# Score maxima of a graph attention layer by key pairs and stored key differences

**Profiler page.** How to read it: one execution, slowest core, us unless ns; L and a number is a source line. 1 busy time by engine, 2 the same in 40 slices (tenths; PEclk the granted TensorE clock), 3 DMA queues, 4 the chain that set the end, 5 groups by cost and what they waited for, 6 DMA issues and landing times. The chain is left out here.

```text
span 2456.4 us, 37548 instructions
## 1 busy us (share of the span) xinstructions
PE 2179.5 (89%) x12769; PEld 939.0 (38%) x12770; DVE 1943.8 (79%) x1989; ACT 1208.2 (49%) x1655; POOL 350.6 (14%) x437
## 2 busy tenths in 40 slices
PE   5999999999588888888887988898888989699998
PEld 3555555567233333333333222222222222255554
DVE  7888887233499999999999999999999999543223
ACT  4777776467322222222220878787887878200000
POOL 2333332111000000000000001193020110310000
PEclk8999999999799999999999999999999999799999
DMA  0000000366500000000000544444444444100000
GB/s 21 0 0 0 0 0 22 113 226 236 177 7 10 7 7 7 10 7 7 7 10 21 131 112 120 111 122 115 118 115 108 122 112 116 36 1 1 1 9 18
DMA packets 266224, 145.17 MB, mean 59 GB/s; under 512 B 169667, under 2 KB 261081, under 8 KB 266098
## 3 DMA queue, kind: packets, MB, share of 16 engines
q1 hardware_dynamic: 265244, 143.02, 20.9%
q10 hardware_dynamic: 854, 0.42, 0.1%
HBM read 103.40 MB, written 39.97 MB: 58 GB/s over the span
## 5 line engine op out<-in xcount | busy, mean ns | idle before, releaser
L1263 DVE TENSOR_REDUCE max_mx<-ps 128x1 f32<-128x1536 f32 (+1 forms) x400 | 682.8, 1782 | 17.5 <-PE ps L1231 17.5
L1509 DVE SCALAR_TENSOR_TENSOR counts<-counts,att_a 128x1792 f32<-128x1792 f32 x263 | 532.2, 2072 | 24.5 <-ACT counts L1480 24.5
L1480 ACT ACTIVATE counts<-ps 128x896 f32<-128x896 f32 x526 | 453.9, 916 | 109.8 <-PE ps L1407 109.0
L1407 PE MATMUL ps<-att_q,att_k 99*128 99x448 bf16 x1400 | 335.1, 363 | 29.4 <-issue 25.0
L1231 PE MATMUL ps<-max_mask,max_far 128*128 128x512 bf16 x1400 | 333.1, 354 | 0.0
L1243 ACT ACTIVATE max_mask<-counts 128x1536 bf16<-128x1536 bf16 (+1 forms) x50 | 75.5, 1509 | 513.3 <-PE ps L1231 501.7
L478 ACT ACTIVATE counts<-ps 128x899 f32 x261 | 247.2, 947 | 99.5 <-PE ps L426 99.5
L1416 PE MATMUL ps<-counts,att_v 128*32 128x448 f32 x2104 | 255.4, 557 | 45.2 <-DVE counts L1509 15.4
L1407 PEld LDWEIGHTS ps<-att_q,att_k 99*128 99x128 bf16 x1400 | 109.8, 98 | 354.4 <-issue 169.9
L422 PE MATMUL ps<-hot 128*128 128x192 bf16 (+1 forms) x523 | 232.3, 460 | 6.3 <-DVE hot L331 6.3
L1225 PE MATMUL ps<-counts,max_q 96*128 96x512 bf16 (+1 forms) x700 | 169.0, 358 | 70.1 <-DVE max_mx L1263 41.9
(11 more groups left out here) (210 smaller groups left out, 2424.2 us busy)
## 6 DMA issues: line engine op xcount, KB each, us to landing
att_k<-keys SPq DMA_DIRECT2D x175, 198.0 KB
att_v<-values SPq DMA_DIRECT2D x175, 128.0 KB
counts_turned<-counts SPq DMA_DIRECT2D x25, 784.0 KB, 4.7
att_a<-counts_turned SPq DMA_DIRECT2D x175, 112.0 KB
max_q<-queries SPq DMA_DIRECT2D x25, 192.0 KB, 3.0
att_q<-queries SPq DMA_DIRECT2D x24, 173.2 KB
queries<-fl_cuts SPq DMA_DIRECT2D x24, 128.0 KB
keys<-fl_cuts SPq DMA_DIRECT2D x24, 128.0 KB
```

The source lines that it names most:

```text
L1263: v.tensor_reduce(mx[b % 2][:, h, part:part + 1], halves[n % 2][:, 0:hi - lo], axis=AX.X, op=ALU.max)\
L1407: last = nc.tensor.matmul(m.bank[2 * (n % NS) + z][:, 0:CW], k[i][:, 2 * h + z, :], q[:, 2 * h + z, :], start=True, stop=True)
L1480: nc.scalar.activation(e[n % NE][:, :, :], m.ps[:, 2 * (n % NS):2 * (n % NS) + 2, 0:CW], ACT.Exp).then_inc(exped, 1)
L1509: v.scalar_tensor_tensor(w, w, 1.0, a[i % DG][:, :].unsqueeze(1).to_broadcast([P, 4, CW]), op0=ALU.min, op1=ALU.mult).then_inc(weighed, 1)
```

**Starting point.**

| what | value |
|---|---|
| median of 3 runs | 2459.38 us (2458.54 to 2459.58) |
| span of the profiled execution | 2456.4 us (its own time was not recorded apart from the span) |
| busy in it: PE, DVE, ACT, POOL | 2179.5, 1943.8, 1208.2, 350.6 us |
| mean granted TensorE clock | 0.972 of full speed |
| first and last maximum of `score_maxima` start at | 649.3 and 1341.4 us |

**Computes.**

```python
Q = jax.nn.relu(x @ query_kernel + query_bias)[row]
K = jax.nn.relu(x @ key_kernel + key_bias)[col]
...
att = jnp.sum(Qh * Kh, axis=-1)
smax = jax.ops.segment_max(att, row, num_segments=num_nodes)
sexp = jnp.exp(att - smax[row])
alpha = sexp / jax.ops.segment_sum(sexp, row, num_segments=num_nodes)[row]
```

**Patch.** The columns of a part are split into pairs of halves, a and b. For six of the eight heads TensorE makes two half-width products: one with the stored differences of the keys (a - b), and one with the keys of b. To each it adds a mask product, now with -1 on the diagonal and a finite bound from the largest query and key. ScalarE takes relu of the first into SBUF, and VectorE adds the second to it and takes the maximum in one instruction of half the width, since max(a, b) = b + relu(a - b). The other two heads get no mask product: VectorE subtracts the mask and takes the maximum in one instruction, one for each half. GpSimd makes the two half masks and their difference; ScalarE sums the degrees in place. `first_layer` makes, cuts and stores the key differences, and computes the bound. The semaphores of `edge_tables` are given back, and the attention's clip constant is another.

```diff
-PARTS = ((0, 1536), (1536, NP))
-FAR = -1.0e30
+PAIR_W = (256, 256, 256, 256, 192, 192, 160)
+PAIR_AT = tuple(sum(PAIR_W[:c]) for c in range(len(PAIR_W) + 1))
+PAIRS = PAIR_AT[-1]
+PARTS = ((0, PAIR_AT[3]), (PAIR_AT[3], PAIRS))
+PAIRED = 6
+FINITE = 1.0e30
+ALONE_AFTER = (1, 3)
...
+            def store_gaps(p):
+                sp.wait_ge(gap_cut, p + 1)
+                for g in range(NX):
+                    sp.dma_start(kd[g * HD:(g + 1) * HD, :, PAIR_AT[p]:PAIR_AT[p + 1]].rearrange("r h n -> h r n"),
+                                 gap_cuts[:, K_PIECES[g], 0:PAIR_W[p]]).then_inc(gap_stored, 16)
...
+            pe.wait_ge(topped, 3)
+            pe.wait_ge(x1_copied, NCH)
+            nc.tensor.matmul(bank_x[:, 0:1], all_ones, bound[:, 2:3], start=True, stop=True).then_inc(bounded, 1)
...
+            def split_gap(n):
+                cs.link(v.tensor_copy(gap_cuts[:, 0, 0:n], gap[:, 0:n]))
+                cs.link(v.tensor_tensor(gap[:, 0:n], gap[:, 0:n], gap_cuts[:, 0, 0:n], op=ALU.subtract))
+                cs.link(v.tensor_copy(gap_cuts[:, 1, 0:n], gap[:, 0:n]))
+                v.tensor_tensor(gap_cuts[:, 2, 0:n], gap[:, 0:n], gap_cuts[:, 1, 0:n], op=ALU.subtract).then_inc(gap_cut, 1)
...
+                        v.tensor_reduce(tops[:, 1, p:p + 1], qk[1][:, 0:n], axis=AX.X, op=ALU.max).then_inc(topped_by_chunk, 1)
+                        v.wait_ge(v_made, p + 1)
+                        w2 = PAIR_W[p]
+                        v.tensor_tensor(gap[:, 0:w2], qk[1][0:PR, 0:w2], qk[1][0:PR, w2:2 * w2], op=ALU.subtract)\
+                         .then_inc(gap_made, 1)
+                        v.wait_ge(gap_made, p + 1)
...
+                        split_gap(PAIR_W[p])
+            v.wait_ge(topped_by_chunk, 2 * NCH)
+            ts = Steps(v, topped)
+            v.wait_ge(xr_used, NCH)
+            ts.done(v.memset(all_ones, 1.0))
+            ts.link(v.tensor_reduce(bound[:, 0:2], tops[:, :, :], axis=AX.X, op=ALU.max))
+            ts.link(v.tensor_tensor(bound[:, 2:3], bound[:, 0:1], bound[:, 1:2], op=ALU.mult))
+            v.wait_ge(bounded, 1)
+            v.tensor_single_scalar(m.limit[:, :], bank_x[:, 0:1], 2.0, op=ALU.mult)
...
+        far_b = [sb2(f"far_b{i}", [P, PW], BF16) for i in range(2)]
+        far_a = [sb2(f"far_a{i}", [P, PW], BF16) for i in range(2)]
+        rise_a = sb2("rise", [P, PW], F32)
+        pads = m.at[:, :, NP:ND].bitcast(F32)
...
+        lows = [m.ps[:, 4 * i:4 * i + 2, :].rearrange("p k n -> p (k n)") for i in range(2)]
+        highs = [m.ps[:, 4 * i + 2:4 * i + 4, :].rearrange("p k n -> p (k n)") for i in range(2)]
+        NR = NPT * SB
+        alone = list(range(PAIRED, HH))
+        order = [(0, h) for h in alone]
+        for r in range(NR):
+            for h in range(PAIRED):
+                order.append((r, h))
+                if h in ALONE_AFTER and r + 1 < NR:
+                    order.append((r + 1, alone[ALONE_AFTER.index(h)]))
...
-            pe.wait_ge(far_ready, 1)
-            for b in range(SB):
-                pe.wait_ge(q_loaded[b % 2], 16 * (b // 2 + 1))
-                for part, (lo, hi) in enumerate(PARTS):
-                    for h in range(HH):
-                        n = per * b + HH * part + h
-                        if n in (0, 1, 5):
-                            pe.wait_ge(head_loaded[(h + 3) // 4], (16, 64, 48)[(h + 3) // 4])
-                        if n >= 2:
-                            pe.wait_ge(maxed, n - 1)
-                        for col in range(lo, hi, 512):
-                            w = min(512, hi - col)
-                            nc.tensor.matmul(halves[n % 2][:, col - lo:col - lo + w], q[b % 2][:, h, :],
-                                             kk[h][:, col:col + w], start=True, stop=False)
-                        if h == 0:
-                            pe.wait_ge(masked, NPT * b + part + 1)
-                        for col in range(lo, hi, 512):
-                            w = min(512, hi - col)
-                            last = nc.tensor.matmul(halves[n % 2][:, col - lo:col - lo + w], far[:, :],
-                                                    mask[(NPT * b + part) % NM][:, col - lo:col - lo + w],
-                                                    start=False, stop=True)
-                        last.then_inc(scored, 1)
+            def columns(w):
+                return [(c, min(512, w - c)) for c in range(0, w, 512)]
+            pe.wait_ge(ready, 1)
+            for n, (r, h) in enumerate(order):
+                b = r // NPT
+                lo, w = width(r)
+                pair = h < PAIRED
+                if r % NPT == 0 and h in (0, PAIRED):
+                    pe.wait_ge(q_loaded[b % 2], 16 * (b // 2 + 1))
+                if b == 0:
+                    pe.wait_ge(keys_loaded[key_group(r, h)], 16 * key_loads(key_group(r, h)))
+                if n >= 2:
+                    if order[n - 2][1] < PAIRED:
+                        pe.wait_ge(risen, pairs_to[n - 1])
+                    else:
+                        pe.wait_ge(half_maxed, alones_to[n - 1])
+                for c, k in columns(w):
+                    last = nc.tensor.matmul(lows[n % 2][:, c:c + k], q[b % 2][:, h, :], kk[h][:, 0, lo + c:lo + c + k],
+                                            start=True, stop=not pair)
+                if pair:
+                    pe.wait_ge(far_gap_made, r + 1)
+                    for c, k in columns(w):
+                        last = nc.tensor.matmul(lows[n % 2][:, c:c + k], minus, far_a[r % 2][:, c:c + k],
+                                                start=False, stop=True)
+                last.then_inc(half_scored, 1)
+                if n >= 2:
+                    pe.wait_ge(maxed, n - 1)
+                for c, k in columns(w):
+                    last = nc.tensor.matmul(highs[n % 2][:, c:c + k], q[b % 2][:, h, :], kk[h][:, 1, lo + c:lo + c + k],
+                                            start=True, stop=not pair)
+                if pair:
+                    for c, k in columns(w):
+                        last = nc.tensor.matmul(highs[n % 2][:, c:c + k], minus, far_b[r % 2][:, c:c + k],
+                                                start=False, stop=True)
+                last.then_inc(scored, 1)
 
         @block.scalar
         def _(act):
-            def make(b, part):
-                r = NPT * b + part
-                lo, hi = PARTS[part]
-                if r >= NM:
-                    act.wait_ge(scored, HH * (r - NM + 1))
-                nc.scalar.activation(mask[r % NM][:, 0:hi - lo], m.at[:, b, lo:hi], ACT.Copy,
-                                     accum_out=degree[part][:, b:b + 1]).then_inc(counted, 1)
-                act.wait_ge(counted, r + 1)
-                nc.scalar.activation(mask[r % NM][:, 0:hi - lo], m.at[:, b, lo:hi], ACT.Relu, bias=one[:, :], scale=-1.0)\
-                    .then_inc(masked, 1)
-
-            act.wait_ge(far_ready, 2)
-            for b in range(SB):
-                for part in range(NPT):
-                    make(b, part)
+            def count(j):
+                b, i = j // ND_PIECES, j % ND_PIECES
+                a = m.at[:, b, i * DPW:(i + 1) * DPW]
+                if i == 0:
+                    act.wait_ge(far_a_made, NPT * (b + 1))
+                    act.wait_ge(far_b_made, NPT * (b + 1))
+                nc.scalar.activation(a, a, ACT.Copy, accum_out=degree[:, b, i:i + 1]).then_inc(counted, 1)
+            for h in alone:
+                load_keys(act, 1, h)
+            for h in range(PAIRED):
+                load_keys(act, 1, h)
+            for n, (r, h) in enumerate(order):
+                lo, w = width(r)
+                if h < PAIRED:
+                    k = pairs_to[n]
+                    act.wait_ge(half_scored, n + 1)
+                    if k >= 2:
+                        act.wait_ge(maxed, pair_at[k - 2] + 1)
+                    nc.scalar.activation(rise(k, w), shaped(k, lows[n % 2][:, 0:w]), ACT.Relu).then_inc(risen, 1)
+                elif r >= NPT:
+                    count(alones_to[n] - ND_PIECES)
+            for i in range(ND_PIECES):
+                count(ND_PIECES * (SB - 1) + i)
+        @block.gpsimd
+        def _(pool):
+            def make(r, z, to):
+                b, (lo, w) = r // NPT, width(r)
+                for c0, c1 in key_pieces(r % NPT):
+                    wide, at = PAIR_W[c0], FIRST[c0] * P
+                    a = m.at[:, b, at:at + 2 * wide * (c1 - c0)].rearrange("p (c z n) -> p c z n", z=2, n=wide)[:, :, z]
+                    o = to[:, PAIR_AT[c0] - lo:PAIR_AT[c1] - lo].rearrange("p (c n) -> p c n", n=wide)
+                    last = pool.tensor_scalar(o, a, 0.5, m.limit[:, :], op0=ALU.is_lt, op1=ALU.mult)
+                return last
+            for r in range(NR):
+                lo, w = width(r)
+                if r >= 2:
+                    pool.wait_ge(scored, last_of[r - 2] + 1)
+                    pool.wait_ge(far_gap_made, r - 1)
```

(194 more changed lines are left out.)

**Estimate beforehand.** VectorE (10 us a round) and TensorE (10.6) were to bind without fully overlapping: 11.6 us a round, 580 us, 115 us less. About 10 us of added costs gave 2355 us, between 2300 and 2415.

**Effect.** The kernel now needs 1.0% less time.

The changed kernel takes 2432.91 us (median of 4 runs, 2429.19 to 2435.36) against 2459.48 us before: ratio 0.9896, 95% interval 0.9882 to 0.9909. It is 27 us faster; 2355 us, with 2300 to 2415, had been forecast. The profiled execution took 2429.19 us.

The account below looks back on a forecast made before the run.

Parts of the forecast that it names:

- VectorE's instruction on a half: In a round's ten VectorE instructions of about 784 columns: one should take about 1.0 us, a round 10 us.
- TensorE's floor of 10.6 us a round: In the stage of the maxima: TensorE streams 7/8 of the columns, 7/8 of 603 us over 50 rounds.
- the forecast's own prices for a pair and a lone head: In a round: TensorE needs about 1.4 us for a pair and 0.7 for a head alone.
- the costs at the edges of the stage: Last chunk, bound and mask buffers, named beside the first layer: they add about 10 us.
- The step that failed: End of a round: GpSimd's mask difference waits for the second lone head, ending with VectorE's last two pairs or 1-2 us later.
- GpSimd's difference of the masks: Behind the second lone head: 2 to 3.6 us, at 1.3 to 2.4 us per 512 elements.
- its way to a slower kernel: GpSimd's comparisons 4 us each, difference as long: round over 14.5 us, about 2500 us; chance of slower 0.07.
- The hand-over of the difference: After the second lone head: GpSimd's difference, then TensorE and ScalarE follow in a chain.
- its TensorE time: In the stage of the maxima: 10.6 us a round, from 603.3 us busy at a granted clock of 0.99.
- the base: The old stage of the maxima: 696 us, with one round costing 13.9 us.

**Why the prediction was wrong.**

The direction was right and the gain a quarter of what was forecast: 27 us, not 104. The stage has 50 rounds; a round is one part of one block of rows with its eight heads, six of them as pairs of halves and two as lone heads, which have no mask product. What was right: VectorE's instruction on a half takes 0.96 to 1.02 us, as forecast from the old maxima and a two-input instruction; TensorE's floor of 10.6 us a round is what the kernel reaches when GpSimd's masks are left out (10.6 us a round, 2315.5 us), though the forecast's own prices for a pair and a lone head, 1.4 and 0.7 us, add up to 9.8; and the costs at the edges of the stage came to about 9.5 us against the 10 forecast (the first round was through 7.2 us later, and after the last maximum the next stage began 2.3 us later). That agreement is luck in part: at the end VectorE waits 2.1 us for ScalarE's last degree sums, a term that the forecast didn't have.

**The step that failed** is the one on GpSimd. The prediction put GpSimd's difference of the masks on the path of a round, behind the second lone head, and left the two comparisons that make the masks out of it, without a reason; only its way to a slower kernel had them, at 4 us each. They run beside TensorE and VectorE, but in a closed loop: GpSimd works in order, so the comparisons for the next round start when the difference of this one is made; the next lone head's second half needs the second comparison; and the next difference, which overwrites a mask, needs the second lone head to have read it. Measured in the changed kernel, the loop is 1.64 us of difference (2 to 3.6 had been forecast), 3.49 + 3.49 us of comparisons over 800 columns and 4.23 us of VectorE's work, 12.95 us with the gaps; with comparisons over 768 columns it is 1.70 + 2.85 + 2.85 + 4.23 us, 11.66 with the gaps. These alternate, so the loop alone takes 12.3 us a round. The forecast had 11.6 us; the rounds took 12.95.

**The main cause of the small gain is the lateness of GpSimd's comparisons.** With the comparisons alone left out, and the difference still made in every round behind the second lone head, the kernel took 2312.2 us, 121 us less than the changed kernel; with all of GpSimd's masks left out it took 2315.5 us. The hand-over of the difference, which the prediction had in the path, is thus free by itself. And with nothing left out, but the first lone head of a round placed one pair later, so that the loop holds one pair less of VectorE's work, it took 2366.4 us.

**The second cause hangs on the first: TensorE's clock.** The prediction took no slower clock into account: its TensorE time came from the old stage, where the granted clock was 0.99. In the changed kernel TensorE stands up to 2.5 us behind the late mask, and soon after it the same products take 0.85 us where they took 0.50; the granted clock of that stretch (1011 to 1014 us) is 0.53, that is 1.2 GHz for nearly all of it, and 1.00, or 2.4 GHz, before and after. Over the stage it is 0.92. With extra products in that wait the clock stayed at 1.00 and the kernel took 2395.4 us, 38 us less, though VectorE's wait for the mask was the same 75.9 us to the tenth. The Trainium skill, page "TensorE: Matmul & The Clock Gate", section "Part 1: The HAM clock gate", says that the slow clock is TensorE's resting state and that activity releases it. The trace agrees: 0.53 after the standing, 1.00 where extra products filled it. The slow products lengthen the same loop: GpSimd waits 26.3 us in all until TensorE has read a mask, and 0 us where the extra products hold the clock; its wait behind VectorE is 10 us shorter there.

How the time went: the old rounds took 13.71 us between the end of the first (671.2 us) and the last maximum (1343.2 us), the new ones 12.95 us (678.4 to 1313.1 us). 49 x 0.76 is 37 us gained; 9.5 us are lost at the edges; 28 remain. Of the 78 us between forecast and result 66 are 49 rounds at 12.95 and not 11.6 us: 31 of them are there at the full clock too, where a round took 12.23 us with the extra products, and the other 35 go with the slow clock. The last 12 come from the base: the forecast divided the whole old stage, 696 us, into 50 rounds of 13.9 us and replaced them all, but the first round took 25 us of it, 11 more than a later one. TensorE's waits for the first keys, 18.4 and 6.5 us before and 24.9 us after, stayed.

What the two causes cost can't be added: the extra products take the clock's 38 us away and leave the wait, and leaving out the comparisons takes both away, 121 us. How much of the 66 us gained by moving the lone head is the clock's (0.94 there) was not measured.

**What to carry to other kernels.**

When work moves to an engine that was idle, don't compare its sum with the others' sum (here 7.8 us a round of 13); write down what it waits for and who waits for it, and if that closes a loop, add up the loop with every engine's part, for a round can't be shorter than that sum. Such a loop is shortened as well by moving a consumer in the order, without less work. And a wait of some 2 us on TensorE, once a round, can cost time again afterwards, in a halved clock (here 38 us of 2433): look at the granted clock of the stage, not only at who waits.

**What the runs showed of the hardware that was not expected.**

- On GpSimd a comparison with multiplication, one input and a scalar from SBUF, takes 2.85 us for 128x768 bf16, and a subtraction of two inputs of that size 1.64 us. The four sizes (160, 256, 384 and 768 columns: 0.82, 1.14, 1.57 and 2.85 us) lie on a line of about 0.29 us and 3.3 ns a column ((2849 - 819) / 608). The Trainium skill, page "GPSIMD Engine Reference", section "4.1 Engine selection", says that two-input elementwise work is about half as fast on GpSimd as on VectorE, and one-input work about at line rate; by that the comparison would be the cheaper of the two. The trace differs: it has two operations on its one input and was the dearer, 2.85 against 1.64 us. Here the measurement decides.
- A piecewise comparison pays per piece: 800 columns in three pieces take 3.49 us, 23% more than 768 in one.
- VectorE's instruction with two inputs, one of them in PSUM, and a running maximum costs the same about 1 us whether the other input is float32 or bf16 and whether the output goes to SBUF or back to PSUM (0.956 and 0.983 us for 768 columns). GpSimd's work beside it doesn't slow it: 0.956 us with it, 0.953 us without. Nor does VectorE's work show in GpSimd's: the two comparisons from 1001.47 to 1008.43 us take 3.49 us each, though VectorE stands still for 2.23 us during the second.
- Products that nobody uses, put where TensorE would stand behind the late mask, made the kernel 38 us faster (2395.4 against 2432.9 us).
